# Three quarters of the q/k projections moved beside the score chain, in half steps, and the cast of the output weights moved beside the last heads

## What was changed

Sixteen half steps of 256 columns (heads 0 to 3) stay ahead of the score chain. The other 48 run inside it, one in every second batch of the first 32 of each 40: projection on TensorE in batch b, rotation on VectorE at the end of batch b+1, squares on GpSimd, sums on TensorE and Ln and Exp on ScalarE in batch b+3. Inside the chain they use PSUM banks 6 and 7. The transfers of q and k rows to DRAM are issued by GpSimd in place of SyncE, and q/k weights for the later heads by SyncE between strips. The normalised input no longer shares memory with the chain's buffers; q and k tiles of a head have two buffers in place of three. The output weights are loaded and cast during batches 125 to 160, through the two buffers of the q/k weights.

```diff
@@ -112,26 +113,27 @@
...
+    ZB = [SBA(f"zb{i}", [128, 2048], F32, offset=70784 + 8192 * i) for i in range(4)]
+    QTS = [SBA(f"qts{i}", [HD + 1, T], BF16, offset=132224 + 8192 * i) for i in range(2)]
+    KTS = [SBA(f"kts{i}", [HD + 1, T], BF16, offset=136320 + 8192 * i) for i in range(2)]
+    RT = [[SBA(f"rt{i}_{k}", [128, 256], F32, offset=158976 + 4096 * i + 1024 * k)
+           for k in range(4)] for i in range(2)]
+    WQK = [[SBA(f"wqk{i}_{k}", [128, 1024], BF16, offset=167168 + 4096 * i + 2048 * k)
+            for k in range(2)] for i in range(2)]
+    RQ = [[SBA(f"rq{i}_{k}", [128, 256], BF16, offset=175360 + 1024 * i + 512 * k)
...
@@ -225,6 +227,17 @@
     def last_batch(a):
 
         return 10 * (a // 4) + (0, 2, 5, 9)[a % 4]
+
+    def step_at(b):
+
+        if b < 0 or b >= 120 or b % 2 or b % 40 >= 32:
+            return None
+        return 16 * (b // 40 + 1) + b % 40 // 2
+
+    def set_cast_at(b):
+
+        r = step_at(b + 3)
+        return r // 8 if r is not None and r % 8 == 0 and r > 16 else None
 
     def halves(widths):
 
@@ -348,35 +361,19 @@
                     dst = bass.AP(POOL[2 + hf], hh * 32, [[1024, 128], [128, 8], [1, 32]])
                     load(dst, src, S[f"qkld{hf}"])
 
-        qk_weights(0)
-        for b in range(8):
-            g, side = b // 2, b % 2
-            if b + 1 < 8:
-                qk_weights(b + 1)
-            for J in range(NJB):
-                r = b * 4 + J
-                hs, ts = slice(4 * g, 4 * g + 4), slice(J * 512, (J + 1) * 512)
-                e.wait_ge(S["rope_rr"], r + 1)
-                for k in range(2):
-                    load(qk_d[hs, side, 32 * k:32 * k + 32, ts],
-                         RQ[r % 3][k][:, :], S[f"qks{r % 3}"])
-                e.wait_ge(S["rope_q"], r + 1)
-                load(qk_d[hs, side, HD, ts],
-                     bass.AP(Q0[r % 3], 0, [[32 * 512, 4], [1, 512]]), S[f"qks{r % 3}"])
-
         def head(h):
-            if h >= 3:
-                e.wait_ge(S["at_av"], 10 * (h - 2))
-            load(QTS[h % 3][:, :], qk_d[h, 0], S[f"qt{h % 3}"])
-            load(KTS[h % 3][:, :], qk_d[h, 1], S[f"qt{h % 3}"])
-
-        for i in range(3):
-            e.wait_ge(S[f"qks{i}"], 48 * len(range(i, 32, 3)))
-        for h in range(3):
-            head(h)
-        for m in range(2):
-            e.wait_ge(S["wv_cast"], 16)
-            load(POOL[m % 2][:, :], woutT_r[:, m, :], S[f"wold{m % 2}"])
+            if h >= 2:
+                e.wait_ge(S["at_av"], 10 * (h - 1))
+            if h % 4 == 0:
+                for i in range(3):
+                    e.wait_ge(S[f"qks{i}"], 48 * len(range(i, 16 * (h // 4 + 1), 3)))
+            load(QTS[h % 2][:, :], qk_d[h, 0], S[f"qt{h % 2}"])
+            load(KTS[h % 2][:, :], qk_d[h, 1], S[f"qt{h % 2}"])
+
+        for b in range(4):
+            qk_weights(b)
+        head(0)
+        head(1)
 
         for a in range(NH * NJB):
             e.wait_ge(S["at_ev"], a + 1)
@@ -388,11 +385,17 @@
                 e.wait_ge(S["at_ot"], a - 1)
             load(RB[a % 2][:, :], bass.AP(rd_d.tensor, a * 512, [[0, HD], [1, 512]]),
                  S[f"rb{a % 2}"])
-            if a % 4 == 3 and a // 4 + 3 < NH:
-                head(a // 4 + 3)
-        for m in range(2, NM):
-            e.wait_ge(S["wo_cast"], m - 1)
-            load(POOL[m % 2][:, :], woutT_r[:, m, :], S[f"wold{m % 2}"])
+            if a % 4 == 1 and a > 4 and a // 4 + 1 < NH:
+                head(a // 4 + 1)
+            if a in (6, 15, 22, 31):
+                qk_weights(4 + (6, 15, 22, 31).index(a))
+            if a >= 48 and a % 2 == 0:
+                m = (a - 48) // 2
+                if m < 2:
+                    e.wait_ge(S["qk_cast"], 16)
+                else:
+                    e.wait_ge(S["wo_cast"], m - 1)
+                load(POOL[2 + m % 2][:, :], woutT_r[:, m, :], S[f"wold{m % 2}"])
         e.wait_ge(S["wo_cast"], 8)
         e.wait_ge(S["qk_cast"], 16)
         for j in range(NJ + 3):
@@ -587,47 +590,54 @@
             i.then_inc(S["v_mm"], 1)
             free[bank] = ("v_ev", i_v + 1)
 
+        def project(r):
+            b, J = r // 8, r % 8
+            out = PB[r % 4] if r < 16 else PB[6]
+            e.wait_ge(S["qk_cast"], 2 * (b + 1))
+            if r < 4:
+                wait_bank(r)
+            elif r < 16:
+                e.wait_ge(S["rope_rr"], r - 3)
+            elif r > 16:
+                e.wait_ge(S["rope_rr"], r)
+            for hf in range(2):
+                for m in range(NM):
+                    i = e.matmul(out[:, hf * 256:(hf + 1) * 256],
+                                 WQK[b % 2][hf][:, m * 128:(m + 1) * 128],
+                                 lnxT[:, m * T + J * 256: m * T + (J + 1) * 256],
+                                 start=(m == 0), stop=(m == NM - 1))
+            i.then_inc(S["qk_mm"], 1)
+
         def rope_sums(r):
             e.wait_ge(S["rope_sq"], r + 1)
-            if r >= 2:
-                e.wait_ge(S["rope_q"], r - 1)
-            e.matmul(PB[4 + r % 2][:, :], BLKD[:, :], SQ[r % 2][2][:, :], start=True,
+            if r:
+                e.wait_ge(S["rope_q"], r)
+            e.matmul(PB[7][:, 0:256], BLKD[:, :], SQ[r % 2][2][:, :], start=True,
                      stop=True).then_inc(S["rope_mm"], 1)
 
-        for r in range(32):
-            b, J = r // 4, r % 4
-            e.wait_ge(S["qk_cast"], 2 * (b + 1))
-            for hf in range(2):
-                bank = 2 * (r % 2) + hf
-                wait_bank(bank)
-                for m in range(NM):
-                    i = e.matmul(PB[bank][:, :], WQK[b % 2][hf][:, m * 128:(m + 1) * 128],
-                                 lnxT[:, m * T + J * 512: m * T + (J + 1) * 512],
-                                 start=(m == 0), stop=(m == NM - 1))
-                free[bank] = ("rope_rr", r + 1)
-            i.then_inc(S["qk_mm"], 1)
+        for r in range(16):
+            project(r)
             if r:
                 rope_sums(r - 1)
-        rope_sums(31)
+        rope_sums(15)
 
         def scores(b):
 
             h, Jq, jk0, widths = batch(b)
             if b % 10 == 0:
-                e.wait_ge(S[f"qt{h % 3}"], 32 * (h // 3 + 1))
+                e.wait_ge(S[f"qt{h % 2}"], 32 * (h // 2 + 1))
             for half in range(2):
                 n = 2 * b + half
                 if n >= 2:
                     e.wait_ge(S["at_z"], n - 1)
                 elif n == 0:
-                    e.wait_ge(S["rope_rr"], 32)
-                    e.wait_ge(S["rope_q"], 32)
+                    e.wait_ge(S["rope_rr"], 16)
                 at = 0
                 for v in (2 * half, 2 * half + 1):
                     jk, w = jk0 + v, widths[v]
                     i = e.matmul(PP[n % 2][:, at:at + w],
-                                 KTS[h % 3][:, jk * 128:(jk + 1) * 128],
-                                 QTS[h % 3][:, (Jq + 1) * 512 - w:(Jq + 1) * 512],
+                                 KTS[h % 2][:, jk * 128:(jk + 1) * 128],
+                                 QTS[h % 2][:, (Jq + 1) * 512 - w:(Jq + 1) * 512],
                                  start=True, stop=True)
                     at += w
                 i.then_inc(S["at_sc"], 1)
@@ -653,8 +663,12 @@
         for b in range(NBAT + 4):
             if b < NBAT:
                 scores(b)
+            if step_at(b) is not None:
+                project(step_at(b))
             if b >= 4:
                 values(b - 4)
+            if step_at(b - 3) is not None:
+                rope_sums(step_at(b - 3))
 
 
         e.wait_ge(S["at_ot"], 64)
@@ -902,15 +916,16 @@
             for hf in range(2):
                 e.wait_ge(S[f"qkld{hf}"], 64 * (b + 1))
                 if b >= 2:
-                    e.wait_ge(S["qk_mm"], 4 * (b - 1))
+                    e.wait_ge(S["qk_mm"], 8 * (b - 1))
                 e.tensor_copy(out=WQK[b % 2][hf][:, :],
                               in_=POOL[2 + hf][:, :]).then_inc(S["qk_cast"], 1)
 
         def rope(r):
 
-            side, J = (r // 4) % 2, r % 4
-            cs, sn = CREPS[:, J * 512:(J + 1) * 512], SREPS[:, J * 512:(J + 1) * 512]
-            x1, x2 = PB[2 * (r % 2)][:, :], PB[2 * (r % 2) + 1][:, :]
+            side, J = (r // 8) % 2, r % 8
+            cs, sn = CREPS[:, J * 256:(J + 1) * 256], SREPS[:, J * 256:(J + 1) * 256]
+            bank = PB[r % 4] if r < 16 else PB[6]
+            x1, x2 = bank[:, 0:256], bank[:, 256:512]
             t1, t2, t3, t4 = (t[:, :] for t in RT[r % 2])
             r1, r2 = (t[:, :] for t in RQ[r % 3])
             e.wait_ge(S["qk_mm"], r + 1)
@@ -935,10 +950,19 @@
                 e.tensor_sub(out=r2, in0=t4, in1=t3).then_inc(S["rope_rr"], 1)
 
         qk_cast(0)
-        for r in range(32):
-            if r % 4 == 0 and r // 4 + 1 < 8:
-                qk_cast(r // 4 + 1)
+        qk_cast(1)
+        for r in range(16):
             rope(r)
+        qk_cast(2)
+
+        def out_cast(m):
+
```

(79 more changed lines are left out.)

## The program it belongs to

```python
x = x + 0.5 * ffn(layernorm(x))        # mixture of 8 experts, top 2
x = x + attn(layernorm(x))             # x: (8, 2048, 1024)
x = x + 0.5 * ffn(layernorm(x))

def attn(x, W_qkv, W_out, hyp_k):      # 16 heads of 64
    q, k, v = split(x @ W_qkv.T)       # by heads
    q, k = rope(q), rope(k)
    q0 = sqrt(hyp_k + sum(q * q)); k0 = sqrt(hyp_k + sum(k * k))
    inner = q @ k.T - q0 * k0.T
    dis = sqrt(hyp_k) * arccosh(maximum(-inner / hyp_k, 1 + 1e-6))
    weight = where(causal, 1 / (1e-6 + dis), -inf)
    return (softmax(weight) @ v) @ W_out.T
```

## Baseline

| what | value |
|---|---|
| time, median of 3 runs (lowest to highest) | 5769.75 us (5756.3 to 5784.51) |
| the profiled execution: time, span of its slowest core | 5766.66 us, 5765.1 us |
| PE busy | 3658.7 us (63%) |
| DVE busy | 3042.6 us (53%) |
| ACT busy | 2641.1 us (46%) |
| POOL busy | 268.4 us (5%) |

### One profiled run, no edit

How to read it: one execution, slowest core, us unless ns; L and a number is a source line. 1 busy time by engine, 2 the same in 40 slices (tenths; PEclk the granted TensorE clock), 3 DMA queues, 4 the chain that set the end, 5 groups by cost and what they waited for, 6 DMA issues and landing times.

```text
span 5765.1 us, 86923 instructions; the slowest of 8 cores (5736.3 to 5765.1 us)
## 1 busy us (share of the span) xinstructions
PE 3658.7 (63%) x21056; PEld 1955.5 (34%) x21080; DVE 3042.6 (53%) x4118; ACT 2641.1 (46%) x2401; POOL 268.4 (5%) x241
## 2 busy tenths in 40 slices
PE   1699999887883455333333333324699999887881
PEld 1566666433331122001010000002566666433330
DVE  3233333464667445677777777755233333565666
ACT  2222222233333311899999999972222222333332
POOL 2000000000001133000000000002000000000003
PEclk9899999999996677555555555557899999999995
DMA  7666667799996322000000000016666666899996
GB/s 248 187 218 204 207 204 218 257 306 304 304 321 210 99 48 53 24 14 9 14 9 14 13 10 13 6 42 208 195 216 209 205 205 220 270 321 304 327 310 218
DMA packets 379447, 975.15 MB, mean 169 GB/s; under 512 B 115060, under 2 KB 155892, under 8 KB 313492
## 3 DMA queue, kind: packets, MB, share of 16 engines
q1 hardware_dynamic: 295236, 823.52, 45.7%
q10 hardware_dynamic: 73552, 112.49, 5.4%
q0 software_dynamic: 10240, 33.56, 1.7%
HBM read 806.27 MB, written 163.05 MB: 168 GB/s over the span
## 4 chain that ended last, share of the span: by engine, by line
PE 42%; DMA 17%; ACT 15%; issue 13%; DVE 10%; POOL 2%; SPq 1%; DVEq 0%; ACTq 0%; POOLq 0%
PE pp L500 35%; DMA ht<-h 8%; ACT tb L1040 8%; ACT zb L1040 6%; PE pp L515 4%; DVE zb L968 4%; DMA ys<-yo 3%; PE pp L604 1%; DMA y<-pool 1%; DMA xrow<-xs 1%; POOL xs L1215 1%; PE pp L583 1%; DMA xB<-pool 1%; DVE yac L833 1%; SPq L250 1%
## 5 line engine op out<-in xcount | busy, mean ns | idle before, releaser
L500 PE MATMUL pp<-wu,xT 128*128 x9984 | 1391.1, 270 | 101.8 <-issue 38.1
L500 PE MATMUL pp<-wq,ht 128*128 x4992 | 1154.3, 388 | 251.0 <-DMA ht<-h 113.6
L500 PEld LDWEIGHTS pp<-wu,xT 128*128 128x128 bf16 x9984 | 956.3, 96 | 517.8 <-issue 317.0
L1040 ACT ACTIVATE gel<-pp 128x512 bf16<-128x512 f32 (+1 forms) x640 | 375.0, 586 | 1308.1 <-PE pp L500 1175.9
L647 PE MATMUL pp<-eb,vp 128*65 128x512 bf16 (+3 forms) x640 | 261.1, 562 | 1000.8 <-ACT eb L1040 602.8
L818 DVE COPY hst<-pp 128x512 bf16<-128x512 bf16 (+1 forms) x640 | 265.1, 417 | 1169.9 <-PE pp L515 690.1
L1040 ACT ACTIVATE wq<-stg 128x2048 bf16<-128x2048 f32 x240 | 457.6, 1910 | 864.7 <-DMA stg<-wdn 690.3
L833 DVE TENSOR_TENSOR yac<-pp,yac 128x512 f32<-128x512 f32 x936 | 646.4, 691 | 380.9 <-PE pp L500 288.4
L500 PEld LDWEIGHTS pp<-wq,ht 128*128 128x128 bf16 x4992 | 493.6, 99 | 911.0 <-issue 498.2
L1040 ACT ACTIVATE zb<-zb 128x2048 f32<-128x2048 f32 (+1 forms) x320 | 524.6, 1640 | 0.1
L647 PEld LDWEIGHTS pp<-eb,vp 128*65 128x65 bf16 x640 | 87.4, 161 | 1179.5 <-issue 1170.5
(11 more groups left out here) (135 smaller groups left out, 2183.2 us busy)
## 6 DMA issues: line engine op xcount, KB each, us to landing
stg<-wup SPq DMA_DIRECT2D x256, 1024.0 KB, 6.4
stg<-wdn SPq DMA_DIRECT2D x256, 1024.0 KB, 11.1
ht<-h SPq DMA_DIRECT2D x288, 512.0 KB, 9.0
h<-hst ACTq DMA_DIRECT2D x288, 256.0 KB, 5.9
xrow<-xs SPq DMA_DIRECT2D x78, 256.0 KB, 3.7
ys<-yo ACTq DMA_DIRECT2D x156, 128.0 KB, 4.1
pool<-x SPq DMA_DIRECT2D x32, 512.0 KB, 3.9
ht<-h SPq DMA_DIRECT2D x32, 384.0 KB, 4.9
```

Of the source, the lines that this page charges most:

```text
L500: i = e.matmul(out, stationary[k], w_tiles[k][..., bass.ds(col, 256)], start=(k == 0), stop=(k == n - 1))
L1040: return e.activation(out=dst, in_=src, func=func, **kw)
```

## A guess before measuring

The prediction took ScalarE to bound the attention stage, with a mostly waiting projection stretch ahead, paced by a cross-engine loop and weight loads. It summed 5769.75 - 200 - 16 + 48 + 25 = about 5627 us, range 5585 to 5685.

## On the chip

Faster: a run takes 3.4% less time than it did.

The changed kernel takes 5574.58 us (median of 4 runs, 5564.16 to 5585.68) against 5766.8 us of the kernel before in the same comparison; the ratio is 0.9664, 95% interval [0.9631, 0.9697], that is 175 to 213 us less. The forecast was 5627 us, 5585 to 5685.

What follows compares the result with a forecast made beforehand.

Steps and rivals of the forecast that it cites:

- 73 us for pairs and waits: Score chain: 48 us for Ln and Exp pairs on ScalarE plus 25 us allowed for waits.
- I put 95 us: First q/k projection to first score: 16 half steps of about 5 us plus initial loads, 95 us against 295.5.
- since fixed latencies do not halve: Stretch before the first score: reason given for about 5 us a half step, against 9.2 us a full step.
- I add 25 us: Chain: allowance for VectorE awaiting output weights, q/k weights queued ahead of small transfers, and projections delaying scores, 25 us.
- a pair costs 1.0 us: 48 us: ScalarE in the chain: 48 Ln and Exp pairs on 256 columns, about 0.48 and 0.42 us plus the wait between.
- some 16 us: Tail before the output projection: the cast of the output weights leaves it, saving some 16 us.
- The way to the slower side: TensorE before the next scores: 16 half-clock matmuls, about 5 us, exposed to ScalarE 48 times, giving about 5840 us.

## Review

### Why the prediction was right in direction and too high

The main cause of the gain stands as forecast: three quarters of the q/k projections moved from a stretch in which ScalarE mostly idled (from the first projection to the first score) into the score chain, which ScalarE bounds; there they fill idle time of TensorE, VectorE and GpSimd and leave only two short ScalarE operations each on the path. The stretch fell from 295.7 to 79.5 us and the chain grew from 1532.8 to 1584.0 us. With all 64 half steps put back ahead of the chain, in the same rebuilt loop, the ratio to the kernel before is 0.9958, interval [0.9937, 0.9979], in place of 0.9664: the loop and the moved casts of the output weights alone give some 24 of the 192 us.

The Trainium skill, "Perfetto Trace Analysis", section Optimization Strategy, says that where a kernel has regimes with different most-contended engines, interleaving the regimes may help. This trace agrees: moving the 48 half steps took 199 us off the stretch (278.8 to 79.5 us) and put 43 us on the chain (1540.9 to 1584.0 us).

The mechanism held; the steps that failed are sizes in the sum, all on the cautious side: the stretch that stays was put 16 us too long, and the chain's growth 22 us too high (73 us for pairs and waits, 51 measured). With the kernel before at 5769.75 us, as in the forecast, the measured terms give 5769.75 - 216 - 16 + 51 = 5589 us, 38 us under the forecast of 5627 and still inside its range. That the time came out at 5574.58, 10 us below the range, takes 14 us more: 3 us by which the kernel before was faster in the comparison, and the 11 us that no stage shows, whose cause stays open.

- *"I put 95 us" for the stretch that stays; it measured 79.5.* The forecast took 5 us a half step, more than half of the 9.2 us of a full step, "since fixed latencies do not halve", and 15 us for the rest. That reason failed: latencies no longer set the pace. In the old loop GpSimd waited more than it worked. Its first square of a step in the kernel before (core 6, 1850 to 2300 us) has 288.9 us of idle time ahead of it, 123.8 of them ahead of the first step and so 165 between the steps, against 97 us of work on the squares; ahead of every fourth step, for which a new set of weights is loaded, the gap was 16 to 17 us:

```profile
L1247 POOL TENSOR_TENSOR sq<-rq 128x512 bf16<-128x512 bf16 x30 | 31.1, 1038 | 288.9 <-DVE rq L930 207.9 <-DVE rq L935 81.0
```

  In the new loop, with four PSUM banks in turn, GpSimd works nearly without a gap: the 16 half steps start 3.7 to 4.8 us apart on core 0, most of them 3.9 us. Timeline of core 0 after, GpSimd's operations of one half step and the first of the next:

```profile
2041.77 0.63 POOL L1287 TENSOR_TENSOR sq<-rq 128x256 bf16<-128x256 bf16 x1
2042.35 0.62 POOL L1288 TENSOR_TENSOR sq<-rq 128x256 bf16<-128x256 bf16 x1
...
2043.11 0.67 POOL L1290 TENSOR_TENSOR sq<-sq,sq 128x256 bf16<-128x256 bf16 x1
...
2043.72 1.39 POOL L1292 DMA_DIRECT2D qk<-rq  x2
...
2045.10 0.57 POOL L1276 DMA_DIRECT2D qk<-q  x1
...
2045.69 0.62 POOL L1287 TENSOR_TENSOR sq<-rq 128x256 bf16<-128x256 bf16 x1
```

  0.63 + 0.62 + 0.67 + 1.39 + 0.57 = 3.88 us of work from 2041.77 to 2045.69, 3.92 us. A DMA issue holds GpSimd for 0.57 us (q, from 4 rows) to 0.7 us (rq, from 128 rows), three of them for half of the 3.9 us. That GpSimd sets the pace is read from the trace; no run changed it. The 16 half steps took 67 us of it, from 2029.36 to 2096.57, or 4.2 us each, and what stands around them 13 us. With all 64 half steps ahead of the chain the stretch was 278.8 us, 4.4 us each with everything.

- *"I add 25 us" for waits that VectorE, the DMA queue and TensorE might pass on to ScalarE; about 11 came.* VectorE did stop for the output weights, 46.2 us at seven casts, but ScalarE saw 5.6 us of it in six waits of at most 1.1 us (core 0; 2.0 us at most on any core). With the casts put back behind the chain it fell from 1584.0 to 1577.1 us: 7 us. TensorE waited 353.0 us ahead of the inserted projections, for the one bank that a rotation had not yet freed, and no wait of ScalarE in the chain ends with TensorE. The time of the matmuls cost nothing either: with 2 of the 16 matmuls the chain was 1584.0 us again. Behind two of the loads of q/k weights that were queued ahead of the strips' small transfers VectorE waited 6.6 us in all, and ScalarE did not. That the batches in flight are what hides these waits is argued here, not tested.

- *Ln and Exp, "a pair costs 1.0 us: 48 us"; it cost 0.83 us, 40 in all.* The operations were sized right, 453 and 416 ns measured against 0.48 and 0.42 us, but the wait between them, which was to make it 1.0 us, came to 4.7 us in all 48 pairs together, 0.1 us a pair. With the pairs left out the chain was 40 us shorter. Of the chain's growth of 51 us, 40 are the pairs and 7 the casts; of the other 4, 3 are what the projections, rotations, transfers and weights of the half steps cost: without the pairs the chain was 1544.1 us, without any half step in it 1540.9 us.

- *The casts out of the tail, "some 16 us".* Right: from the last Exp to the first matmul of the output projection it was 29.6 us and is 13.7. What the casts take from the chain, 7 us, was in the 25 us, and leaves a gain of 9 to 11 us.

- *The way to the slower side, 5 us of matmuls exposed 48 times.* That would have made 5840 us. It did not happen: over 950 us of the chain ScalarE is busy 946 us with full projections and with 2 of their 16 matmuls.

### What to carry to other kernels

Where a chain is bound by one engine without gaps and a stretch before it by the latency of a loop, move the loop's steps into the chain and charge only what they put on the bound engine; here that was 0.83 us of the 4.4 us of a half step. Before adding an allowance for waits of the other engines, compare each wait with the time that the bound engine has work in hand: waits of 7 us on VectorE reached ScalarE as 1 to 2 us, and waits of up to 13 us on TensorE not at all. Read such a change by stage lengths from the trace, over all cores: here they agreed to 8 us or better, where the whole time of the unchanged kernel before moved by 22 us from one comparison to the next.

### What the runs showed that was not expected

The granted TensorE clock inside the chain rose with the inserted matmuls: over 2150 to 3100 us it is 0.51 where each half step in the chain does 2 of its 16 projection matmuls, 1.2 GHz nearly throughout, and 0.58 where it does all 16; with no half step in the chain it is 0.50 (2400 to 3300 us). A score matmul of 512 columns took 618 ns on average with 2 of 16 and 531 ns with all (core 0, same stretch, in this order):

```profile
L639 PE MATMUL pp<-qts,kts 65*128 65x512 bf16 x267 | 133.9, 618 | 11.1 <-DVE zb L978 10.9
```

```profile
L638 PE MATMUL pp<-qts,kts 65*128 65x512 bf16 x267 | 111.9, 531 | 14.0 <-DVE zb L977 13.9
```

VectorE's operation of two SBUF inputs stretches when it starts while one of GpSimd's squares runs. On core 6 before, with 512 columns, 16 of the 17 that started so took 1.45 to 1.59 us, and the other 47 took 0.69 us; on core 0 after, with 256 columns, all three that started so took 0.56 to 0.76 us, and the other 125 took 0.42 us. Timeline after, core 0: the same VectorE operation takes 0.76 us beside GpSimd's L1290 and 0.42 us beside GpSimd's DMA issues.

```profile
2039.17 0.67 POOL L1290 TENSOR_TENSOR sq<-sq,sq 128x256 bf16<-128x256 bf16 x1
2039.36 0.76 DVE L943 TENSOR_TENSOR rq<-rt,rt 128x256 bf16<-128x256 f32 x1
...
2043.72 1.39 POOL L1292 DMA_DIRECT2D qk<-rq  x2
...
2044.31 0.42 DVE L943 TENSOR_TENSOR rq<-rt,rt 128x256 bf16<-128x256 f32 x1 [0.48 <-DVE rt L937]
```

The Trainium skill, "SBUF — State Buffer", section SBUF: two separate sides, states that a VectorE operation with two SBUF inputs and a GpSimd operation that reads SBUF take turns at a shared port pair, and that the later one waits for the whole instruction. The trace agrees in kind: the operation that began at 2039.36, while GpSimd's ran until 2039.84, ended at 2040.12, where it would have ended at 2039.78 alone. A wait to the very end of GpSimd's operation would have put its end at 2040.26, so by these spans it waited a little less than that.
